# Crossed sums of pair 3 first, and two idle products on TensorE

## The chip, the core and the metric

The kernel runs on one core of a Trainium2 chip. The metric is device time in microseconds (us) of one execution; the median of several runs is compared. The core's engines run side by side and meet at semaphores: TensorE (PE in the rows, its weight loads PEld), VectorE (DVE), ScalarE (ACT), GpSimd (POOL), and SyncE (SP), which here only issues transfers.

## The reference

The input x has 8 images of 16 x 16 pixels with 64 channels. Two layers follow each other. The first is self-attention over the 256 pixels of an image, the second a depthwise 3 x 3 convolution in which the centre tap is replaced by adding the input itself:

```python
xf = x.reshape(b, n, c)                      # b 8, n 256, c 64
f, g, hh = xf @ Wf + bf, xf @ Wg + bg, xf @ Wh + bh
attn = softmax(einsum('bnd,bmd->bnm', g, f), axis=-1)
y = gamma * (einsum('bnm,bmc->bnc', attn, hh) @ Wo + bo) + xf
out = depthwise_conv(y, kernel * mask_of_centre) + y
```

Everything is float32, and every pixel of the output needs nine terms: y itself and eight shifted copies of y, each times one weight per channel.

## The kernel before

Channels lie on partitions. Two images make a pair, one on partitions 0 to 63, the other on 64 to 127; so there are four pairs (0 to 3), and each tile of a pair is 128 x 256. "Batch i" below is image i. All orders are written out by hand: each engine has one list of calls, and semaphores join the lists. There is no planner.

Attention, per batch: `score(i)` (TensorE, L437) makes the 256 x 256 scores in PSUM, `row_max(i)` (VectorE, L291) their maxima, `exponentiate(i)` (ScalarE, L237) the exponentials and their sums, `invert(i)` (VectorE, L296) the reciprocals, `normalise(i)` (GpSimd L188, for batch 6 ScalarE L244) the weights. `flip(i)` (TensorE, L449) transposes the weights in four products into `flip_bank[i % 2]`, and `keep_flip(i)` (VectorE L300 or ScalarE L248) copies them to SBUF. `make_values(q)` (L424) makes the values of two pairs at once, with Wh and Wo multiplied into one matrix ahead. `mix(j)` (TensorE, L464) applies the weights of pair j, and `residual(j)` (VectorE, L307) adds bias and x: that is y of the pair, in a padded tile.

Convolution, per pair, split over three engines. Eight outer taps are dealt out by tables. TensorE does some of them as products with diagonal matrices in `convolve(j)`: `STRAIGHT` taps (L485) add an image onto its own partitions, `CROSSED` taps (L486) onto the partitions of the other image of the pair, in another bank, so that four products, two images times straight and crossed, work in four quarters of the array beside each other. In float32 each such product is two passes in the trace. VectorE does the rest of the taps (`tap(j, n)`, L320), each a multiply and add that needs the one before. Then three things have to be added: VectorE's `acc`, the straight sums, and the crossed sums, whose halves are swapped.

For pairs 0 to 2 VectorE adds the straight sums to `acc` (`add_straight`, L327), ScalarE copies the crossed sums to their own halves (`uncross`, L252 and L253), GpSimd adds both (`add_crossed`, L194), and SyncE stores the pair (L163). For pair 3 VectorE does it alone, in three instructions: `add_straight(3)`, then `add_last_crossed(0)` and `(1)` (L334), one half each, into `result`; SyncE stores it (L165). SyncE's list holds the stores of pairs 0, 1, 2 and 3 in this order, each behind its wait.

Pairs 2 and 3 have three straight and three crossed taps on TensorE and two on VectorE; pairs 0 and 1 have two, two and four. `convolve(3)` is the last call in TensorE's list. The bank of its crossed sums is that of pair 0, the bank of its straight sums is `bank[7]`.

The kernel begins with seven bf16 products of a constant of ones, 512 columns each (L491), that no one reads; they run while the first loads are under way.

Of the kernel before, what the change touches and what calls it, by code (L numbers as in the profile page):

```python
# [34 lines left out]
ALU = mybir.AluOpType  # L35
# [3 lines left out]
P = 128  # L39
# [4 lines left out]
PAIR = P // C  # L44
PAIRS = B // PAIR
# [8 lines left out]
OUTER = [t for t in range(len(TAPS)) if t != CENTRE]  # L54
PE_DIAGS = 6
STRAIGHT = [(0, 1), (0, 1), (0, 1, 4), (0, 1, 4)]
CROSSED = [(2, 3), (2, 3), (2, 3, 5), (2, 3, 5)]
DVE_TAPS = [[t for n, t in enumerate(OUTER) if n not in STRAIGHT[j] + CROSSED[j]] for j in range(PAIRS)]
FLIPPED_BY_ACT = (3, 5, 6, 7)

# [15 lines left out]
def attention_then_depthwise(nc, x, pack_a, pack_b, out):  # L76
    with ExitStack() as ctx:  # L77
# [3 lines left out]
        def sem(name):  # L81
            return ctx.enter_context(nc.semaphore(name))
# [45 lines left out]
        pool_weights_set, act_weights_set = sem("pool_weights_set"), sem("act_weights_set")  # L128
        act_flipped, dve_flipped = sem("act_flipped"), sem("dve_flipped")
        mix_psum, y_set, conv_psum, conv_step = sem("mix_psum"), sem("y_set"), sem("conv_psum"), sem("conv_step")  # L130
        part_set, uncrossed_set = sem("part_set"), sem("uncrossed_set")
        result_set, last_set, stored = sem("result_set"), sem("last_set"), sem("stored")
        unit = nc.const_aps.tensor(1.0, [P, 512], BF16)

        def tap_view(j, t):
            dy, dx = TAPS[t]
            return y[:, j, dy:dy + ROWS, dx:dx + COLS]
# [4 lines left out]
        def straight(j):  # L142
            return mix_bank[j][:, N:2 * N]

        def crossed(j):
            return crossed_bank[j][:, 0:N]
# [9 lines left out]
        @block.sync  # L156
        def _(sp):
            first = AHEAD + QPAIRS * N
            sp.dma_start(wx[:, 0:first], x[:, 0:first]).then_inc(x_in[0], 16)
            sp.dma_start(wx[:, first:], x[:, first:]).then_inc(x_in[1], 16)  # L160
            for j in range(PAIRS - 1):
                sp.wait_ge(result_set, j + 1)
                sp.dma_start(out[:, j, :], result[:, j, :]).then_inc(stored, 16)  # L163
            sp.wait_ge(last_set, PAIR)
            sp.dma_start(out[:, PAIRS - 1, :], result[:, PAIRS - 1, :]).then_inc(stored, 16)  # L165
            sp.wait_ge(stored, 16 * PAIRS)

# [114 lines left out]
        def _(dve):  # L282
# [30 lines left out]
            def tap(j, n):  # L313

                if n == 0:
                    dve.wait_ge(y_set, j + 1)
                else:
                    dve.wait_ge(conv_step, done[j, n - 1])
                t = DVE_TAPS[j][n]
                nc.vector.scalar_tensor_tensor(acc[:, j], tap_view(j, t), pa[:, TAP + t:TAP + t + 1],  # L320
                                               acc[:, j] if n else tap_view(j, CENTRE), ALU.mult, ALU.add).then_inc(conv_step, 1)
                done[j, n] = len(done) + 1

            def add_straight(j):
                dve.wait_ge(conv_step, done[j, len(DVE_TAPS[j]) - 1])
                dve.wait_ge(conv_psum, j + 1)
                nc.vector.tensor_tensor(acc[:, j].rearrange("p r c -> p (r c)"), straight(j),  # L327
                                        acc[:, j].rearrange("p r c -> p (r c)"), ALU.add).then_inc(part_set, 1)

            def add_last_crossed(b):  # L330
                if b == 0:
                    dve.wait_ge(part_set, PAIRS)
                rows, other = slice(C * b, C * b + C), slice(C * (1 - b), C * (1 - b) + C)
                nc.vector.tensor_tensor(result[rows, PAIRS - 1, :], crossed(PAIRS - 1)[other],  # L334
                                        acc[rows, PAIRS - 1].rearrange("p r c -> p (r c)"), ALU.add).then_inc(last_set, 1)

            def value_bias():

# [46 lines left out]
            tap(2, 1)  # L385
            tap(3, 0)
            tap(3, 1)
            add_straight(2)
            add_straight(3)
            add_last_crossed(0)  # L390
            add_last_crossed(1)

        @block.tensor
        def _(pe):
# [21 lines left out]
            def make_values(q):  # L416
                if q == 0:
                    pe.wait_ge(wv_set, PAIR)
                    pe.wait_ge(bias_set, 1)
                    pe.wait_ge(split_set, 2)  # L420
                for j in range(QPAIRS):
                    for h in range(HALF):
                        at = N * j + P * h
                        last = nc.tensor.matmul(value_bank[q][:, at:at + P], xc[:, QPAIRS * q + j, P * h:P * h + P],  # L424
                                                wv[:].rearrange("p b c -> p (b c)"), start=True, stop=True)
                last.then_inc(value_psum, 1)

            def score(i):
# [8 lines left out]
                    last = nc.tensor.matmul(score_bank[i % 4][:, N * h:N * h + N], g[:, P * h:P * h + P], f, start=True, stop=True)  # L437
                last.then_inc(score_psum, 1)

            def flip(i):  # L440
                if i == 6:
                    pe.wait_ge(act_weights_set, 2)
                else:
                    pe.wait_ge(pool_weights_set, 2 * (i + 1 - (i > 6)))
                if i >= 2:
                    pe.wait_ge(*flipped_by(i - 2))
                for k in range(HALF):
                    for h in range(HALF):
                        last = nc.tensor.transpose(flip_bank[i % 2][:, N * k + P * h:N * k + P * h + P],  # L449
                                                   weights[:, i, h, P * k:P * k + P], ident[:])  # L450
                last.then_inc(flip_psum, 1)
# [16 lines left out]
            def convolve(j):  # L468
                pe.wait_ge(y_set, j + 1)
                if j == 0:  # L470
                    pe.wait_ge(tap_set, PE_DIAGS)
                    pe.wait_ge(exp_set, 2 * 5)
                elif j == 1:
                    pe.wait_ge(exp_set, 2 * 6)
                elif j == 2:
                    pe.wait_ge(exp_set, 2 * 7)
                else:
                    pe.wait_ge(uncrossed_set, 2)
                taps = len(STRAIGHT[j])
                for n in range(taps):  # L480
                    flags = {"start": n == 0, "stop": n == taps - 1}
                    direct, cross = STRAIGHT[j][n], CROSSED[j][n]
                    for b in range(PAIR):
                        rows, other = slice(C * b, C * b + C), slice(C * (1 - b), C * (1 - b) + C)
                        nc.tensor.matmul(straight(j)[rows], tap_diag[rows, direct, :], tap_view(j, OUTER[direct])[rows], **flags)  # L485
                        last = nc.tensor.matmul(crossed(j)[other], tap_diag[rows, cross, :], tap_view(j, OUTER[cross])[rows], **flags)  # L486
                last.then_inc(conv_psum, 1)


# [10 lines left out]
            score(2)  # L500
            make_values(0)
            make_values(1)
            score(3)
            score(4)
            score(5)
            pe.wait_ge(ident_set, 1)
            flip(0)
            flip(1)
            score(6)
            score(7)  # L510
# [52 lines left out]
```

## Time and profile before

| what | value |
|---|---|
| runs shown | 30.54, 30.2, 30.54 us; median 30.54 |
| the profiled execution | 30.2 us, of which span 28.5 us |
| busy, share of the span | TensorE 79%, weight loads 48%, VectorE 66%, ScalarE 62%, GpSimd 47% |
| mean granted clock of TensorE | 0.992 |
| lines with the largest share of the chain | L485 15%, L464 14%, L491 11%, L449 10%, L291 9% |
| SyncE's transfers out | 4 of 128 KB |

The span is the time from the first to the last instruction that the profiler saw; the time of the execution has 1.7 us around it. "Busy" is an average over stages with different bounds, and a busy engine need not be the one that sets the end. The chain is followed back from the last instruction, at each step to what released it; that is where a saving can show. Starts and durations in rows are us from the span's start, and those of matrix products overlap, since they are pipelined.

### The profile page before, as it was taken

The numbers are of one execution on the slowest core, as the hardware profiler recorded it, in microseconds if no ns is written. First come the engines' busy times: TensorE is split into PE (matmuls) and PEld (weight loads), VectorE is DVE, ScalarE is ACT, GpSimd is POOL, SyncE is SP. The second block draws the span as 40 slices with busy tenths as digits, with TensorE's granted clock in tenths as the row PEclk, the third lists the DMA queues.
The fourth block names the chain that finished last, engine by engine and source line by source line (L and its number), as shares of the span: only waits on it lengthen the run. The fifth ranks groups of instructions, "written<-read, shape, count | busy, mean of one in ns | idle before, by whom it ended". The sixth has DMA issues, their size and how long they took to land.

```text
span 28.5 us, 647 instructions
## 1 busy us (share of the span) xinstructions
PE 22.5 (79%) x223; PEld 13.6 (48%) x223; DVE 18.9 (66%) x47; ACT 17.7 (62%) x54; POOL 13.3 (47%) x32
## 2 busy tenths in 40 slices
PE   0899999949996997994999999999999999900000
PEld 0433234608994764654628577739563777200000
DVE  0000000395999959999999999999949999289000
ACT  0059503999699899999999999889930007200000
POOL 2899069800001999775959002970794000550000
PEclk9999999999999999999999999999999999999996
DMA  0047940000000000000000000000001520002250
GB/s 0 0 78 278 376 133 0 0 0 0 0 0 0 0 0 0 0 0 0 0 0 0 23 0 0 0 0 0 0 0 72 202 95 23 0 0 83 101 184 0
DMA packets 1090, 1.17 MB, mean 41 GB/s; under 512 B 256, under 2 KB 832, under 8 KB 1088
## 3 DMA queue, kind: packets, MB, share of 16 engines
q1 hardware_dynamic: 864, 1.08, 11.1%
q10 hardware_dynamic: 224, 0.06, 0.9%
q8 instruction: 2, 0.03, 0.5%
HBM read 0.62 MB, written 0.52 MB: 40 GB/s over the span
## 4 chain that ended last, share of the span: by engine, by line
PE 56%; DVE 21%; ACT 6%; POOL 3%; issue 3%; DVEq 2%; ACTq 0%
PE bank L485 15%; PE bank L464 14%; PE bank L491 11%; PE bank L449 10%; DVE neg_max L291 9%; DVE split L286 6%; ACT expd L237 4%; POOL weights L188 3%; PE bank L403 2%; DVE flipped L300 2%; ACT masked L218 2%; PE bank L437 2%; DVEq L77 2%; DVE acc L327 2%; DVE result L334 1%
## 5 line engine op out<-in xcount | busy, mean ns | idle before, releaser
L188 POOL TENSOR_SCALAR weights<-expd,inv_sum 128x256 f32<-128x256 f32 x14 | 7.0, 516 | 6.5 <-DVE inv_sum L296 6.5
L237 ACT ACTIVATE expd<-bank,neg_max 128x256 f32<-128x256 f32 x16 | 7.5, 490 | 0.4 <-DVE neg_max L291 0.3
L291 DVE TENSOR_REDUCE neg_max<-bank 128x2 f32<-128x512 f32 x8 | 5.3, 676 | 0.3 <-PE bank L437 0.3
L286 DVE SCALAR_TENSOR_TENSOR split<-bank,pa,masked 128x256 fp32r<-128x256 f32 x4 | 1.7, 477 | 5.4 <-ACT masked L218 5.4
L449 PE MATMUL bank<-ident,weights 128*128 128x128 f32 x32 | 4.7, 280 | 0.7 <-POOL weights L188 0.6
L485 PE MATMUL bank<-y,tap_diag 64*64 64x256 f32 x40 | 4.8, 380 | 0.0
L486 PE MATMUL bank<-y,tap_diag 64*64 64x256 f32 x40 | 4.8, 380 | 0.0
L449 PEld LDWEIGHTS bank<-ident,weights 128*128 128x128 f32 x32 | 3.4, 141 | 2.3 <-POOL weights L188 1.4
L464 PE MATMUL bank<-flipped,values 128*64 128x256 f32 x32 | 4.1, 387 | 0.2
L194 POOL TENSOR_TENSOR result<-uncrossed,acc 128x256 f32<-128x256 f32 x3 | 2.3, 785 | 3.9 <-ACT uncrossed L253 2.8
L491 PE MATMUL bank<-const-bfloat16-1.0 128*128 128x512 bf16 x7 | 3.1, 627 | 0.8 <-PEq L555 0.8
L320 DVE SCALAR_TENSOR_TENSOR acc<-y,pa,acc 128x256 f32<-128x256 f32 x8 | 3.6, 474 | 0.0
L237 ACT ACTIVATION_READ_ACCUMULATOR expd<-bank,neg_max 128x1 f32 x16 | 3.5, 219 | 0.0
L485 PEld LDWEIGHTS bank<-y,tap_diag 64*64 64x64 f32 x40 | 2.7, 132 | 1.6 <-DVE y L307 0.4
L218 ACT ACTIVATE masked<-bank,pa 128x256 fp32r<-128x256 f32 x4 | 2.0, 560 | 1.5 <-PE bank L403 1.5
L464 PEld LDWEIGHTS bank<-flipped,values 128*64 128x64 f32 x32 | 2.2, 136 | 1.5 <-issue 1.0
L252 ACT COPY uncrossed<-bank 64x256 f32<-64x256 f32 x3 | 1.1, 369 | 2.9 <-PE bank L486 2.7
L486 PEld LDWEIGHTS bank<-y,tap_diag 64*64 64x64 f32 x40 | 2.7, 132 | 0.0
L437 PE MATMUL bank<-split 32*128 32x256 f32 x16 | 2.2, 321 | 0.7 <-DVE split L286 0.7
L300 DVE COPY flipped<-bank 128x512 f32<-128x512 f32 x4 | 2.7, 674 | 0.0
L213 ACT ACT_TABLE_LOAD x1 | 1.3, 1283 | 1.8 <-PEq L555 1.8
L248 ACT COPY flipped<-bank 128x512 f32<-128x512 f32 x4 | 2.3, 590 | 0.0
(31 smaller groups left out, 25.8 us busy)
## 6 DMA issues: line engine op xcount, KB each, us to landing
out<-result SPq DMA_DIRECT2D x4, 128.0 KB, 1.7
wx<-ahead_x SPq DMA_DIRECT2D x1, 288.0 KB, 2.7
wx<-ahead_x SPq DMA_DIRECT2D x1, 256.0 KB, 3.0
pb<-pack_b ACTq DMA_DIRECT2D x1, 48.2 KB, 3.2
pa<-pack_a ACTq DMA_DIRECT2D x1, 8.5 KB, 2.8
```

The costliest lines, as they stand in the source:

```text
L188: nc.gpsimd.tensor_scalar(weights[:, i, h, :], expd[:, i, h, :], inv_sum[:, i, h:h + 1], 1.0, ALU.mult, ALU.mult).then_inc(pool_weights_se ...
L237: last = nc.scalar.activation(expd[:, i, h, :], score_bank[i % 4][:, N * h:N * h + N], ACT.Exp, bias=neg_max[:, i, h:h + 1], accum_out=row ...
L286: nc.vector.scalar_tensor_tensor(split[:, q, w, :], fg_bank[q][w][:, 0:N], pa[:, BF + w:BF + w + 1], masked[:, q, w, :].bitcast(F32), ALU. ...
L291: nc.vector.tensor_reduce(neg_max[:, i, :], score_bank[i % 4][:].rearrange("p (h m) -> p h m", h=HALF), AX_X, ALU.max, negate=True).then_i ...
L300: nc.vector.tensor_copy(flipped[:, i].rearrange("p h n -> p (h n)"), flip_bank[i % 2][:]).then_inc(dve_flipped, 1)
L320: nc.vector.scalar_tensor_tensor(acc[:, j], tap_view(j, t), pa[:, TAP + t:TAP + t + 1], acc[:, j] if n else tap_view(j, CENTRE), ALU.mult, ...
L437: last = nc.tensor.matmul(score_bank[i % 4][:, N * h:N * h + N], g[:, P * h:P * h + P], f, start=True, stop=True)
L449: last = nc.tensor.transpose(flip_bank[i % 2][:, N * k + P * h:N * k + P * h + P], weights[:, i, h, P * k:P * k + P], ident[:])
L464: last = nc.tensor.matmul(mixed(j)[C * b:C * b + C], values[:, j, k, b, :], flipped[:, PAIR * j + b, k, :], start=(k == 0), stop=(k == HAL ...
L485: nc.tensor.matmul(straight(j)[rows], tap_diag[rows, direct, :], tap_view(j, OUTER[direct])[rows], **flags)
L486: last = nc.tensor.matmul(crossed(j)[other], tap_diag[rows, cross, :], tap_view(j, OUTER[cross])[rows], **flags)
L491: nc.tensor.matmul(bank[0][:], unit[:, 0:P], unit, start=True, stop=True)
```

## The change

Three things. The table `CROSSED` loses its third tap in pair 3, which by the table's rule goes to VectorE as `tap(3, 2)`. `convolve` finishes the crossed sums of pair 3 with its second tap and signals that by a semaphore of its own (`last_cross_psum`), while the third tap has straight products alone; and VectorE adds first the two crossed halves into `acc`, then, in one instruction over both halves (`finish_last`), the straight sums into `result`. `add_straight(3)` is gone, `finish_last` stands last, and `tap(3, 2)` stands ahead of `add_straight(2)`. TensorE gets two idle products like those of the kernel's start, written to `flip_bank[1]`, where nobody reads them: one behind `make_values(1)`, ahead of `score(3)`, and one between `flip(0)` and `flip(1)`.

```diff
-CROSSED = [(2, 3), (2, 3), (2, 3, 5), (2, 3, 5)]
+CROSSED = [(2, 3), (2, 3), (2, 3, 5), (2, 3)]
...
-            sp.wait_ge(last_set, PAIR)
+            sp.wait_ge(last_set, 1)
...
             def add_last_crossed(b):
                 if b == 0:
-                    dve.wait_ge(part_set, PAIRS)
+                    dve.wait_ge(conv_step, done[PAIRS - 1, len(DVE_TAPS[PAIRS - 1]) - 1])
+                    dve.wait_ge(last_cross_psum, 1)
                 rows, other = slice(C * b, C * b + C), slice(C * (1 - b), C * (1 - b) + C)
-                nc.vector.tensor_tensor(result[rows, PAIRS - 1, :], crossed(PAIRS - 1)[other],
-                                        acc[rows, PAIRS - 1].rearrange("p r c -> p (r c)"), ALU.add).then_inc(last_set, 1)
+                nc.vector.tensor_tensor(acc[rows, PAIRS - 1].rearrange("p r c -> p (r c)"), crossed(PAIRS - 1)[other],
+                                        acc[rows, PAIRS - 1].rearrange("p r c -> p (r c)"), ALU.add).then_inc(last_cross_set, 1)
+
+            def finish_last():
+                dve.wait_ge(last_cross_set, PAIR)
+                dve.wait_ge(conv_psum, PAIRS)
+                nc.vector.tensor_tensor(result[:, PAIRS - 1, :], straight(PAIRS - 1),
+                                        acc[:, PAIRS - 1].rearrange("p r c -> p (r c)"), ALU.add).then_inc(last_set, 1)
...
             tap(3, 1)
+            tap(3, 2)
             add_straight(2)
-            add_straight(3)
             add_last_crossed(0)
             add_last_crossed(1)
+            finish_last()
...
+            def keep_warm(times):
+                for _ in range(times):
+                    nc.tensor.matmul(flip_bank[1][:], unit[:, 0:P], unit, start=True, stop=True)
...
+                        if n < len(CROSSED[j]):
+                            cross = CROSSED[j][n]
+                            last = nc.tensor.matmul(crossed(j)[other], tap_diag[rows, cross, :], tap_view(j, OUTER[cross])[rows],
+                                                    start=n == 0, stop=n == len(CROSSED[j]) - 1)
+                    if j == PAIRS - 1 and n == len(CROSSED[j]) - 1:
+                        last.then_inc(last_cross_psum, 1)
...
             make_values(1)
+            keep_warm(1)
             score(3)
...
             flip(0)
+            keep_warm(1)
             flip(1)
```

## Rows read from the trace of the kernel before

**Rows 1.** The page: the chain that ended last, share of the span by engine.
```profile
PE 56%; DVE 21%; ACT 6%; POOL 3%; issue 3%; DVEq 2%; ACTq 0%
```

**Rows 2.** The chain in order of time, where TensorE hands over: start, us, what.
```profile
24.87 0.05 PE bank L486
24.92 0.03 issue
```

**Rows 3.** The timeline's end, 23.0 to 26.7: start, us, engine, line, operation, [idle before].
```profile
23.01 0.48 DVE L320 SCALAR_TENSOR_TENSOR acc<-y,pa 128x256 f32<-128x256 f32 x1
23.52 0.48 DVE L320 SCALAR_TENSOR_TENSOR acc<-y,pa,acc 128x256 f32<-128x256 f32 x1
23.93 0.41 DVE L327 TENSOR_TENSOR acc<-bank,acc 128x256 f32<-128x256 f32 x1
...
24.55 0.73 POOL L194 TENSOR_TENSOR result<-uncrossed,acc 128x256 f32<-128x256 f32 x1 [2.85 <-ACT uncrossed L253]
25.01 0.42 DVE L327 TENSOR_TENSOR acc<-bank,acc 128x256 f32<-128x256 f32 x1 [0.67 <-PE bank L486]
25.30 0.33 SPq L163 DMA_DIRECT2D out<-result  x1
25.47 0.88 DVE L334 TENSOR_TENSOR result<-bank,acc 64x256 f32<-64x256 f32 x2
26.38 0.33 SPq L165 DMA_DIRECT2D out<-result  x1
```

**Rows 4.** The timeline of TensorE in `convolve(3)`: last product of two passes.
```profile
24.07 0.38 PE L486 MATMUL bank<-y,tap_diag 64*64 64x256 f32 x1
...
24.50 0.38 PE L486 MATMUL bank<-y,tap_diag 64*64 64x256 f32 x1
```

**Rows 5.** The timeline of VectorE and GpSimd, 19.6 to 20.3.
```profile
19.61 0.42 DVE L327 TENSOR_TENSOR acc<-bank,acc 128x256 f32<-128x256 f32 x1
19.95 0.47 DVE L320 SCALAR_TENSOR_TENSOR acc<-y,pa,acc 128x256 f32<-128x256 f32 x1
...
20.11 0.90 POOL L194 TENSOR_TENSOR result<-uncrossed,acc 128x256 f32<-128x256 f32 x1 [1.09 <-DVE acc L327]
```

**Rows 6.** Four lines by themselves: ns minimum, median, maximum; first and last start.
```profile
L334 DVE TENSOR_TENSOR result<-bank,acc x2: 419/422/426, 25.5 to 25.9; 64x256 f32<-64x256 f32 x2
...
L194 POOL TENSOR_TENSOR result<-uncrossed,acc x3: 727/730/897, 20.1 to 24.5; 128x256 f32<-128x256 f32 x3
...
L188 POOL TENSOR_SCALAR weights<-expd,inv_sum x14: 477/482/948, 9.1 to 18.5; 128x256 f32<-128x256 f32 x14
...
L449 PE MATMUL bank<-ident,weights x32: 272/273/330, 10.2 to 19.8; 128*128 128x128 f32 x32
```

**Rows 7.** The timeline of SyncE: loads of x, stores of pairs 0 and 1.
```profile
0.78 0.38 SPq L159 DMA_DIRECT2D wx<-ahead_x  x1
1.21 0.43 SPq L160 DMA_DIRECT2D wx<-ahead_x  x1
...
21.04 1.03 SPq L163 DMA_DIRECT2D out<-result  x2
```

**Rows 8.** The timeline of TensorE at the two places of the idle products.
```profile
9.12 1.06 PE L437 MATMUL bank<-split 32*128 32x256 f32 x6 [0.26 <-DVE split L286]
...
11.04 0.66 PE L449 MATMUL bank<-ident,weights 128*128 128x128 f32 x4 [0.19 <-POOL weights L188]
```

**Rows 9.** The chain in order of time, its first products.
```profile
0.82 3.15 PE bank L491 x7
```

**Rows 10.** Windows, 8 to 12: busy by engine, granted clock, DMA.
```profile
8.00:12.00 4.00, 3.50 (x26) 2.59 (x24) 3.63 (x11) 3.90 (x19) 2.78 (x6) 1.00 0.00 0
```

**Rows 11.** The timeline of VectorE behind `score(3)` and `flip(1)`.
```profile
9.68 0.67 DVE L291 TENSOR_REDUCE neg_max<-bank 128x2 f32<-128x512 f32 x1
...
10.72 0.17 DVE L296 RECIPROCAL inv_sum<-row_sum 128x2 f32<-128x2 f32 x1 [0.37 <-ACT expd L237]
...
12.06 0.67 DVE L300 COPY flipped<-bank 128x512 f32<-128x512 f32 x1
```

More of the change, by code:

```diff
@@ L130, in attention_then_depthwise @@
         mix_psum, y_set, conv_psum, conv_step = sem("mix_psum"), sem("y_set"), sem("conv_psum"), sem("conv_step")
+        last_cross_psum, last_cross_set = sem("last_cross_psum"), sem("last_cross_set")
         part_set, uncrossed_set = sem("part_set"), sem("uncrossed_set")
@@ L478, in convolve @@
                     pe.wait_ge(uncrossed_set, 2)
[L479 to L482, printed above, removed]
+                for n in range(len(STRAIGHT[j])):
                     for b in range(PAIR):
                         rows, other = slice(C * b, C * b + C), slice(C * (1 - b), C * (1 - b) + C)
-                        nc.tensor.matmul(straight(j)[rows], tap_diag[rows, direct, :], tap_view(j, OUTER[direct])[rows], **flags)
-                        last = nc.tensor.matmul(crossed(j)[other], tap_diag[rows, cross, :], tap_view(j, OUTER[cross])[rows], **flags)
+                        direct = STRAIGHT[j][n]
+                        last = nc.tensor.matmul(straight(j)[rows], tap_diag[rows, direct, :], tap_view(j, OUTER[direct])[rows],
+                                                start=n == 0, stop=n == len(STRAIGHT[j]) - 1)
+                        if n < len(CROSSED[j]):
[4 more added lines that the diff above has]
+                        last.then_inc(last_cross_psum, 1)
                 last.then_inc(conv_psum, 1)
```

## The prediction

> **What bounds the kernel now.** I read the page's chain shares first, then the end of the chain in order of time, then the queues around that end, and last the two places where TensorE gets an extra product. The profiled span is 28.5 us, and TensorE holds 56% of the chain, VectorE 21% [rows 1]. The last link of TensorE is the convolution of pair 3: its last products leave TensorE at 24.92, VectorE starts `add_straight(3)` at 25.01, the two crossed additions follow at 25.47 and take 0.88 together, and SyncE issues the last store at 26.38 [rows 2, 3]. The tail that the change touches is thus 1.46 us, from 24.92 to 26.38: three VectorE instructions in a row behind one TensorE product. Ahead of it VectorE stands idle for 0.67 us, waiting for that product [rows 3]. The change fills this idle time. What follows the last store's issue is not touched.
>
> **Part 1, the order of pair 3.** TensorE first. The products of a tap go out four at a time, straight and crossed of both batches, in two passes: the one that starts at 24.07 is the last of the second tap, the one at 24.50 the last of the third [rows 4]. Between them lie two passes of about 0.215 each. The change drops the two crossed products of the third tap; the two straight ones still need both passes. Since four ran beside each other in the time of one, dropping two shortens nothing that I can see; I take TensorE's end as unchanged, 24.92 (bounds: unchanged, or 0.43 earlier, worth nothing as shown below). What does move is the time at which the crossed sums are whole: 24.07 + 0.38 = 24.45 instead of 24.50 + 0.38 = 24.88, at VectorE after the 0.13 that lies between 24.88 and 25.01: 24.58.
>
> VectorE then has this queue, each start worked out from a spacing in [rows 3]:
> - `tap(3, 2)`, new: it depends on `tap(3, 1)` as that one depends on `tap(3, 0)`, 23.01 to 23.52, so 0.51 later: 24.03.
> - `add_straight(2)`: independent of the tap before it, 23.52 to 23.93 is 0.41, so 24.44, ending 24.86 (it ended at 24.34).
> - first crossed addition: its sums are there at 24.58, so it waits for nothing but VectorE. The spacing behind `add_straight(2)` is the unknown. Lower bound 0.34, from an addition to the next independent tap, 19.61 to 19.95 [rows 5]. Upper bound 0.46, the spacing of the two crossed additions, which wait for nothing between them: 25.47 + 0.88 - 0.42 = 25.93 for the second [rows 3, 6]. I take 0.46, since that row is itself a crossed addition behind another instruction: 24.90.
> - second crossed addition: 0.46 later by the same row, 25.36.
> - `finish_last`: waits for both, as the first crossed addition waited for `add_straight(3)`, 25.01 to 25.47: 0.46 later, 25.82; 0.42 long, as `add_straight(3)`: 26.24. Its other wait, for the straight sums, is over by 25.01 as now, so TensorE leaves the chain's last link to VectorE.
> - SyncE issues 0.03 later, as now (26.35 to 26.38): 26.27.
>
> So the store leaves 0.11 us earlier (0.23 with the 0.34 spacing). In short: VectorE gives 0.67 of idle time and gets a tap of 0.51 and nearly the same three additions.
>
> The Trainium skill, "VectorE: DVE Perf Modes", section "Two Vector instructions with no wait between them", says that an instruction starts only after all earlier ones have finished when an input or output begins in another group of 32 partitions than that of the instruction before in the same memory. By that rule both crossed additions are held and the sum is the 0.11; the 0.34 row, whose operands all begin at partition 0, would give 0.23. The trace agrees where it can: 0.46 between instructions of 0.42 in the one place, 0.34 in the other.
>
> **What is queued behind.** `add_straight(2)` ends 0.52 later, and GpSimd's `add_crossed(2)` waits for it. It starts at 24.55 now, released by ScalarE [rows 3]; later at 24.86 + 0.08 (19.61 + 0.42 = 20.03 to 20.11 [rows 5]) = 24.94. It runs 0.73, in the worst row 0.90 [rows 6]: it ends at 25.67 to 25.84. SyncE issues the third store 0.02 later and is busy 0.33 with it [rows 3], so SyncE's queue is free at 26.02 to 26.19, before 26.27. The store of pair 2 is then 0.58 ahead of the last one, where it is 1.08 ahead today. The nearest row for two stores close together are those of pairs 0 and 1, issued 0.69 apart (two issues take 1.03, one 0.34 [rows 3, 7]). I take no collision; the bound is that 0.11, the part of 0.69 that is missing, is added and the gain gone. ScalarE's `uncross(2)` and the first three pairs are not touched.
>
> **Part 2, the idle products.** One goes between `make_values(1)` and `score(3)`, where TensorE is idle for 0.26, waiting for the split on VectorE; the other between `flip(0)` and `flip(1)`, where it idles for 0.19, waiting for GpSimd [rows 8]. The price of one: the seven at the start take 3.15 us, 0.45 each [rows 9]; 512 columns in that time is the pace of the lower clock level, 1.2 GHz. At 2.4 GHz my estimate is half, 0.22. From 8 to 12 us the granted clock is 1.00 [rows 10], and all 32 transposes from 10.2 to 19.8 take 0.27 to 0.33 [rows 6], no two levels among them; so 0.22: nothing at the first place, 0.03 at the second. With 0.45 they would make `score(3)` late by 0.19 and `flip(1)` by 0.26. Cover: behind `score(3)`, VectorE's maximum of batch 3 runs at 9.68 to 10.35 and then idles 0.37 for ScalarE [rows 11]; `flip(1)` is done at 11.04 + 0.66 = 11.70 and VectorE copies it at 12.06, 0.36 later, since it is busy with `flip(0)` until then. Both covers hold even at 0.45; if they were gone, the second product would cost 0.03 to 0.26. A gain is excluded in this execution, for the clock stands at 1.00 already. Cost taken: 0.
>
> **The sum.** The profiled execution took 30.20: a span of 28.5 and 1.7 around it. 30.20 - 0.11 = 30.09. It is the fastest of the three runs, whose median is 30.54; the two slower ones are 0.34 above it, and no row tells why. I carry the same 0.11 to the median: **30.43 us**, 0.4% less.
>
> **Rivals.**
> 1. The crossed addition isn't held behind `add_straight(2)`, or the later ones start sooner: gain 0.23, 30.31. For it: the 0.34 row. Against it: the pair of crossed additions itself. Chance 0.12.
> 2. The idle products hold up the clock in executions like the two of 30.54. If the 0.34 is a stretch at 1.2 GHz later than 8.9 us, and they prevent it, the time is 30.54 - 0.34 - 0.11 = 30.09. For it: the spread, and TensorE's waits at just these places. Against it: the profiled execution keeps 1.00 there without them, and the start offers another cause: its seven products run at the lower pace, a later rise of the clock would slow the projections behind them, and no product at 8.9 mends that. The same time would come out if the runs after merely fall like the 30.20. Chance 0.19, of which 0.07 goes below 29.93, should the clock give back more than the spread shows.
> 3. Slower: GpSimd's `add_crossed(2)` is kept waiting by VectorE's crossed additions, which now run right beside it, and the last store queues on SyncE behind the third. The price: one `L188` instruction beside the taps took 0.95 instead of 0.48 [rows 6], 0.47 more; with that the addition takes 1.20, ends at 26.14, the third store is issued at 26.16, and the last one 0.43 behind it (the spacing of the two loads of x [rows 7]) at 26.59: 0.21 later than now, 30.75. It decides from 0.99 on: 24.94 + 0.99 + 0.02 + 0.43 = 26.38. Against it: today's third addition ran beside `add_straight(3)`, also an addition out of PSUM, and took 0.73. Chance 0.09, of which 0.03 is above 31.15, if the last store's packets are slowed too.
> 4. My forecast: 0.60, its own range 30.30 to 30.58 (a gain of 0.24 to a loss of 0.04, with the bound of the store).
>
> **Range and chances.** 30.03 to 30.62: it takes in the forecast, rival 1 and the part of rival 2 at 30.09, and leaves out the 0.07 below, rival 3's 0.09 and a little of the forecast's spread. Faster by over 2% (below 29.93) 0.08, within 2% 0.89, slower (above 31.15) 0.03; about 2% is what a measurement of this kernel can tell from no change.
>
> **What would show it.** In the profile after: TensorE's last product near 24.9 as before; VectorE without its 0.67 of idle time, the first crossed addition 0.46 behind `add_straight(2)`, and `finish_last` near 25.82; the store issued near 26.27; `L194`'s third instruction at 0.73; the chain's end through VectorE alone; the idle products inside the waits at 8.9 and 10.9, the flips' copies at the same times. I am wrong if the idle products show up in the chain, if the third store's issue ends later than `finish_last`, or if anything before 22 us moves at all.

## The result, and the profile after

The changed kernel took 30.98 us (median of 6 executions, 30.62 to 31.29) against 30.54 for the kernel before on the same chip: a ratio of 1.022 with an interval of 1.014 to 1.030. The forecast was 30.43 with a range of 30.03 to 30.62; it is wrong, and on the wrong side. The ratio leaves out executions that lie more than 1.5% above the fastest of their kernel; its interval lies on both sides of 2%, so it doesn't tell whether the kernel is slower by that much.

The profiled execution took 30.62 us: a span of 28.73 and 1.89 around it. Before it was 30.20: 28.46 and 1.74. So 0.27 of the 0.42 lie inside the span and 0.15 outside, where no row of the profile stands.

Inside the span, the tail first. The timeline of the changed kernel from `residual(3)` (L308) on, VectorE, GpSimd and SyncE; start, us, engine, line, operation:

```profile
22.57 0.48 DVE L308 SCALAR_TENSOR_TENSOR y<-bank,bias_y,wx 128x256 f32<-128x256 f32 x1
...
23.87 1.01 DVE L321 SCALAR_TENSOR_TENSOR acc<-y,pa,acc 128x256 f32<-128x256 f32 x2
24.80 0.41 DVE L328 TENSOR_TENSOR acc<-bank,acc 128x256 f32<-128x256 f32 x1
25.24 0.88 DVE L336 TENSOR_TENSOR acc<-bank,acc 64x256 f32<-64x256 f32 x2
26.15 0.42 DVE L342 TENSOR_TENSOR result<-bank,acc 128x256 f32<-128x256 f32 x1
...
25.29 0.72 POOL L195 TENSOR_TENSOR result<-uncrossed,acc 128x256 f32<-128x256 f32 x1 [3.24 <-DVE acc L328]
...
26.04 0.33 SPq L164 DMA_DIRECT2D out<-result  x1
26.60 0.33 SPq L166 DMA_DIRECT2D out<-result  x1
```

This is the tail that [rows 3] show for the kernel before. VectorE's 0.67 us of idle time in front of its first addition of pair 3 is gone: the two taps (L321, the second of them new) end at 24.88, and `add_straight(2)`, the crossed additions and `finish_last` follow without a gap. From the start of `residual(3)` to the last store's issue it is 26.60 - 22.57 = 4.03 us. The kernel before needed 4.16 (its `residual(3)` started at 22.22, its store was issued at 26.38). The tail saves 0.13; the forecast was 0.11.

The page's chain says the same, by engine (shares of the span):

```profile
PE 44%; DVE 30%; issue 7%; ACT 6%; POOL 3%; DVEq 0%; ACTq 0%
```

TensorE went from 56% to 44% and VectorE from 21% to 30% [rows 1]: the chain's end now runs through VectorE from `residual(2)` to `finish_last`, and no product of `convolve(3)` is on it.

But all of this happens 0.35 us later than before (22.57 against 22.22). Where that comes from is seen in the chain in order of time, at its start. First the changed kernel, then the kernel before; start, us, what:

```profile
0.82 3.15 PE bank L508 x7
3.97 1.05 PE bank L412 x8
...
5.11 0.57 ACT masked L219
```

```profile
3.96 0.71 PE bank L403 x8
...
4.76 0.57 ACT masked L218
```

Behind the same seven idle products, the same eight passes of the first projection took 1.05 us instead of 0.71. TensorE still ran at its lower clock when they began: the rise, which the trace records, came 4.88 us from the span's start in this execution and 4.13 in the profile before. Nothing that the change touches has run by then. ScalarE's first mask starts at 5.11 instead of 4.76, and those 0.35 us stay to the end.

The idle products, TensorE's timeline of the changed kernel at the two places:

```profile
9.05 0.38 PE L451 MATMUL bank<-const-bfloat16-1.0 128*128 128x512 bf16 x1
9.48 1.05 PE L446 MATMUL bank<-split 32*128 32x256 f32 x6
...
11.04 0.38 PE L451 MATMUL bank<-const-bfloat16-1.0 128*128 128x512 bf16 x1
11.40 0.44 PE L462 MATMUL bank<-ident,weights 128*128 128x128 f32 x2
```

With the 0.35 taken off, `score(3)` starts at 9.13 (9.12 in [rows 8]) and `flip(1)` at 11.05 (11.04). Both products lie inside waits that were there anyway.

### The profile page after: what moved, and what is told of

It is laid out like the page before. It is cut to its first block, busy times and chain, and to the rows that moved or that the text cites. A ratio compares the mean times of both kernels' runs of the same rounds, so it can differ in the third digit from the quotient of the medians.

```text
span 28.7 us, 645 instructions
## 1 busy us (share of the span) xinstructions
PE 23.3 (81%) x221; PEld 13.8 (48%) x221; DVE 19.4 (68%) x48; ACT 17.6 (61%) x54; POOL 13.3 (46%) x32
## 4 chain that ended last, share of the span: by engine, by line
PE 44%; DVE 30%; issue 7%; ACT 6%; POOL 3%; DVEq 0%; ACTq 0%
PE bank L477 11%; PE bank L508 11%; PE bank L462 10%; DVE neg_max L292 9%; DVE acc L321 6%; PE bank L496 6%; DVE split L287 6%; PE bank L412 4%; ACT expd L238 4%; POOL weights L189 3%; DVE y L308 3%; DVE flipped L301 2%; ACT masked L219 2%; PE bank L446 2%; DVE acc L336 2%
## 5 line engine op out<-in xcount | busy, mean ns | idle before, releaser
L496 PE MATMUL bank<-y,tap_diag 64*64 64x256 f32 x40 | 4.8, 380 | 0.0
L500 PE MATMUL bank<-y,tap_diag 64*64 64x256 f32 x36 | 4.3, 381 | 0.0
L321 DVE SCALAR_TENSOR_TENSOR acc<-y,pa,acc 128x256 f32<-128x256 f32 x9 | 4.1, 474 | 0.1
```

The source lines that it names most:

```text
L496: last = nc.tensor.matmul(straight(j)[rows], tap_diag[rows, direct, :], tap_view(j, OUTER[direct])[rows], start=n == 0, stop=n == len(STRA ...
```

## The experiments

Below, "the time outside" is an execution's time less its span. The spans of single executions are kept to 0.1 us, so a single time outside is good to 0.05; where a profile gives the span to the hundredth, that is used.

Theory A was that the 0.35 is chance, and the change saves its 0.12. Rivals were that the idle products cost the 2% (B), or that the new tail costs it in a way that one profile doesn't show (C).

**The kernel before, unchanged.**

> The kernel before, unchanged, as a second kernel beside itself. Theory A (the 0.35 us by which the changed kernel's profile is late at the convolution comes from where the clock's rise falls in an execution, whatever the kernel): ratio 1.00 within 0.01, single executions spread over 0.3 us or more (30.2 to 30.9), and a profile in which the projection behind the first products (L403, 0.71 us in the first profile) takes anything from 0.7 to 1.1 us. Theory B (the changed kernel is late by what it does): spread no wider than 0.15 us around 30.5 and a projection of 0.7 as before.

Measured: 30.76 (six executions, 30.01 to 31.65); the other side of the comparison, the same kernel, 30.80 (18 executions, 30.17 to 31.93). The profile's chain at the start, then VectorE's `residual(3)` and SyncE's last store:

```profile
3.96 1.05 PE bank L403 x8
...
5.11 0.57 ACT masked L218
```

```profile
22.61 0.48 DVE L307 SCALAR_TENSOR_TENSOR y<-bank,bias_y,wx 128x256 f32<-128x256 f32 x1
...
26.77 0.33 SPq L165 DMA_DIRECT2D out<-result  x1
```

The unchanged kernel has the slow projection too, and its first mask starts at 5.11, to the hundredth where the changed kernel's does. So the late front is the execution's, not the change's. This profile is the fair partner of the changed kernel's: with the same start it issues its last store at 26.77, again 4.16 us after the start of `residual(3)`, and the changed kernel at 26.60. And its span is 28.86 against 28.73: inside the span the change is 0.13 faster.

**The two idle products alone.**

```diff
             make_values(1)
+            keep_warm(1)
             score(3)
...
             flip(0)
+            keep_warm(1)
             flip(1)
```

> The kernel before plus the two idle products, its tail as before. Theory A (they are hidden and the clock's rise is chance): 30.5, ratio 1.00 within 0.01, the products inside the waits at about 9 and 11 us from the span's start. Theory B (the idle products cost the 2%): 30.9 to 31.0, ratio near 1.02. Theory C (the new tail costs it): 30.5.

Measured: 30.82, beside 30.80 for the kernel before; 1.70 to 1.79 outside the span in all six executions, as before. B falls. The products stand in the waits, the next ones close behind them:

```profile
9.39 0.38 PE L442 MATMUL bank<-const-bfloat16-1.0 128*128 128x512 bf16 x1
9.79 1.05 PE L437 MATMUL bank<-split 32*128 32x256 f32 x6
...
11.35 0.38 PE L442 MATMUL bank<-const-bfloat16-1.0 128*128 128x512 bf16 x1
11.70 0.55 PE L453 MATMUL bank<-ident,weights 128*128 128x128 f32 x3
```

**The new tail alone**, the changed kernel without its two `keep_warm(1)`.

> The changed kernel without its two idle products: crossed sums first, nothing else. Theory A: 0.12 us less than before, 30.4, ratio 0.996. Theory B (the idle products cost the 2%): the same 0.12 less, 30.4. Theory C (the new order of pair 3 costs it, in a way the profile of one execution doesn't show): 30.9 to 31.0, ratio near 1.02.

Measured: 30.85 (12 executions), ratio 1.007 (1.002 to 1.012). A and B miss; C's size isn't reached either. What it shows stands outside the rows: the time outside the span is 1.74 to 2.38, 2.04 in the median, while the 86 executions of the kernel before that ran beside these experiments have 1.68 to 1.85. And its profile shows a second thing, in SyncE's waits (engine, line, what it waited for, us, times, longest):

```profile
SPq L77 <- DMA out<-result: 2.2, 1, 2.2
```

That is SyncE's wait for the last store to land. It is 1.4 in the changed kernel's profile and in the one of the kernel before. The store was issued early, at 26.02, and landed 0.8 late.

**The changed kernel once more.**

> The changed kernel as it is, once more, on the chip of the other three. Theory A: the first comparison's 1.02 was the chance of where the clock's rise fell; now 30.4 and a ratio of 0.996 within 0.01, with executions that spread as those of the kernel before. Theories B and C: the ratio stays near 1.02, time 30.9 to 31.0.

Measured: 31.09 (30.77 to 31.18), ratio 1.021 (1.014 to 1.028), and in five of six executions 1.87 to 2.88 outside the span. This time the clock rose early, the profiled span was only 28.25, and yet the execution took 31.18. So A's second half falls: the slowness isn't only chance, part of it is outside the span. The twelve executions of the changed kernel have a mean of 2.06 outside the span, the kernel before 1.74.

**What lies behind the span.** The trace also keeps the transfers that it marks as instructions. Those with 16 KB I take for TensorE's, whose list is by far the longest (223 products and as many weight loads by the page, against 32 to 54 instructions on the other engines); those with 8 KB are on another queue and lie, in every profile, some 8 to 11 us ahead of the span and behind its end, with none in between. For which engine they are is not recorded. The page counts the first kind alone, in its third part: before and after,

```profile
q8 instruction: 2, 0.03, 0.5%
```

```profile
q8 instruction: 1, 0.02, 0.2%
```

and read past the span's end, the records of the profiled executions are these (us from the span's start):

```
kernel          span    outside   16 KB at        8 KB behind the span
before          28.46   1.74      15.98, 23.69    29.52
before_again    28.86   1.73      14.19, 24.25    29.91
idle_only       29.13   1.76      13.80, 24.54    30.21
tail_only       28.91   1.73      15.87, 26.12    29.99
after           28.73   1.89      13.49           29.78, 30.60
after_again     28.25   2.93      13.08, 30.55    29.31, 30.13
```

The kernel before has a second 16 KB transfer under its last products. In the changed kernel it is missing there, and in one execution it comes 2.3 us behind the span, the execution with 2.93 outside. With the new tail alone it comes at 26.12 and lasts to 27.00, among the packets of the last two stores, and the last store is the one that landed 0.8 late. In that trace nearly all packets of the two stores are through by 27.35; the last of them go out one after another until 28.06, as if one of the 16 DMA engines had been held up (the records don't name the engine). And the changed kernel has a second 8 KB transfer behind the span.

The change makes TensorE's list shorter or longer by its parts (products and weight loads by the pages: before 446, idle products alone 450, tail alone 438, both 442) and VectorE's longer by two (one more that computes, 48 against 47, and one that only waits; with the waits the traces have 59 records of VectorE against 57). Theory D: TensorE's list became too short to fetch the next block in time. Rival E: the two new semaphores, or something else of the tail. The Trainium skill, "Runtime: NRT & Kernel Launch", section "Instruction fetch mechanics", says that each engine's sequencer fetches its instructions in 16 KiB blocks by a DMA queue of its own, and that crossing into the next block is mostly hidden. The records of 16 KB agree on the size and stand on a queue of their own (q8), those of 8 KB are half of it; the store that landed 0.8 late is a case that isn't hidden.

**Two more semaphores, nothing else**: pair 3's last product and its first addition signal on semaphores of their own, and the waits for them change alike (one of four such lines is shown).

```diff
...
-                last.then_inc(conv_psum, 1)
+                last.then_inc(last_cross_psum if j == PAIRS - 1 else conv_psum, 1)
```

> The kernel before with two more semaphores: pair 3's straight sums and VectorE's first addition of pair 3 signal on semaphores of their own instead of counting on; TensorE's instructions as before (446). Theory D: time outside the span 1.75, ratio 1.00. Theory E: 2.0 or more, ratio 1.01 or above.

Measured: 30.86, the kernel before 30.86; outside the span 1.69 to 1.77. The semaphores cost nothing.

**The old tail with a shorter TensorE list**: the third crossed tap of pair 3 is left out, and so is its part of the output.

```diff
-                        last = nc.tensor.matmul(crossed(j)[other], tap_diag[rows, cross, :], tap_view(j, OUTER[cross])[rows], **flags)
...
+                        if j < PAIRS - 1 or n < 2:
+                            last = nc.tensor.matmul(crossed(j)[other], tap_diag[rows, cross, :], tap_view(j, OUTER[cross])[rows],
+                                                    start=n == 0, stop=n == (1 if j == PAIRS - 1 else taps - 1))
```

> The kernel before without the third crossed tap of pair 3 (two products, eight instructions fewer: 438 products and weight loads; this part of the output is left out), its tail and its semaphores as before. Theory D: time outside the span 2.0 or more, as in the kernel with the new tail alone; ratio 1.01. Theory E: outside the span 1.75, ratio 1.00.

Measured: 31.36, with 1.74, 1.86, 2.04, 2.39, 2.52 and 2.60 outside the span. The kernel before never had more than 1.85. A shorter TensorE list alone, with old tail, old semaphores and VectorE's old list, lengthens the time outside the span, in four of six executions to 2.0 or more. That is D's expectation, and more. Where the transfer came in those four isn't on record: the profiled execution is the one with 1.74, and has it at 25.17.

**The new tail with TensorE's list filled up**: four idle products of 128 columns behind `convolve(3)`, where TensorE has nothing left to do.

```diff
             convolve(3)
+            for _ in range(4):
+                nc.tensor.matmul(flip_bank[1][:, 0:P], unit[:, 0:P], unit[:, 0:P], start=True, stop=True)
```

> The new tail without the early idle products, and four idle bf16 products of 128 columns behind the last product of TensorE's list, where the engine has nothing left to do (eight instructions: TensorE then issues as many as in the kernel before, 446 products and weight loads instead of 438). Theory D (TensorE's list became shorter, so the 16 KB instruction transfer that the kernel before had at about 24 us, under its last products, comes later, and the execution waits for it behind the span): the transfer is back near 24 to 25 us, the time outside the span is back from about 2.05 to 1.75, and the time is 0.12 below before: 30.4, ratio 0.996. Theory E (the two new semaphores, or something else of the tail, cost it): the time outside the span stays at 2.0 or more, ratio 1.007.

**The changed kernel filled up**, the same with two.

> The changed kernel with two idle products behind TensorE's last one (446 products and weight loads, as before, instead of 442). Theory D: time outside the span 1.75 instead of 1.9 to 2.9, an instruction transfer near 24 us, ratio 0.996. Theory E: outside the span 2.0 or more, ratio 1.02 as the changed kernel had.

Measured: 30.83 (beside 30.86) and 31.04; outside the span 1.68 to 2.13 and 1.71 to 2.18, five of six at 1.93 or above in each. In the first the 16 KB transfer is back at 24.53, and still the time outside is 2.09 in that very execution, with two 8 KB transfers behind the span. In the second it isn't back. D alone falls: something else adds some 0.25. Theory F: VectorE's list too.

**The kernel before with VectorE's list longer by two**: four waits that are long over, in VectorE's idle time. In the trace they are two instructions more (59 records against 57), as some stand with others in one.

```diff
             add_straight(2)
+            dve.wait_ge(pa_in, 16)
+            dve.wait_ge(ones_set, 1)
+            dve.wait_ge(tap_set, 1)
+            dve.wait_ge(wv_zero, 1)
             add_straight(3)
```

> The kernel before with four waits that are long over put in front of add_straight(3), where VectorE is idle: two more instructions in VectorE's list, as many as the change adds; TensorE's list as before. Theory F (what matters is the length of the engines' lists, VectorE's as well as TensorE's, through instruction transfers at the end of the execution): time outside the span 1.9 or more instead of 1.75, ratio 1.005 to 1.01. Theory D (TensorE's list alone): outside the span 1.75, ratio 1.00. Span as before by both.

Measured: 31.01 against 30.83; five of six executions at 1.90 to 2.02 outside the span, and the second 8 KB transfer is there. The spans (28.9 to 29.2, one 30.1) are those of the kernel before. This is the cleanest of the runs: nothing in the kernel is computed differently, nothing is late in the span, and it costs 0.19 by the medians outside (1.94 against 1.75). Its ratio, 1.025 (1.012 to 1.037), is larger than that, but rests on few executions, none of which had the clock's early rise.

**The other way round**: the new tail with four idle products at TensorE's end, and VectorE's list cut to its old length by leaving out three waits that other waits imply. Then the changed kernel with two idle products at the end, and with none, with the same cut.

```diff
...
-                if j == 0:
-                    dve.wait_ge(pads_set, 1)
-                    dve.wait_ge(bias_set, 1)
...
-            dve.wait_ge(pa_in, 16)
 
             split_low(0, 0)
```

> The new tail, four idle products behind TensorE's last one, and VectorE's list cut by two instructions: three waits whose event is implied by a later wait are gone (the one for pack_a at the start, those for the pads and for the bias ahead of the first residual). Both lists are now as long as before. Theory F: time outside the span 1.75, span 0.12 less than before, ratio 0.996. Theory D: it falls, since the same TensorE list with two more VectorE instructions had 1.7 to 2.1. If outside the span stays near 2.05, neither list's length is the cause and something of the tail itself is.

> The changed kernel with both early idle products, two more behind TensorE's last product and VectorE's list cut by the same two instructions: lists as long as before. Theory F: outside the span 1.75, ratio 0.996. If the cause lies in the tail itself: outside the span 2.0, ratio 1.02.

> The changed kernel with VectorE's list cut by the same two instructions and TensorE's left four instructions short. Theory F: between, 1.75 to 2.3 outside the span, as the shortened kernel before had (1.74 to 2.60). Theory that VectorE's list alone matters: 1.75. If the cause lies in the tail itself: 2.0.

Measured: the new tail with both lists as long as before has 1.70 to 1.83 outside the span in all of 12 executions, and a median of 30.51 beside 30.83. Its ratio of 1.0045 (0.999 to 1.010) compares a few of each kernel only; a gain is not shown by it. What is shown is that the tail itself costs nothing outside the span. VectorE and SyncE at its end:

```profile
22.51 0.48 DVE L305 SCALAR_TENSOR_TENSOR y<-bank,bias_y,wx 128x256 f32<-128x256 f32 x1
...
26.10 0.42 DVE L339 TENSOR_TENSOR result<-bank,acc 128x256 f32<-128x256 f32 x1
```

```profile
26.55 0.33 SPq L166 DMA_DIRECT2D out<-result  x1
```

4.04 us from `residual(3)` to the store, as in the changed kernel. The changed kernel with VectorE's list cut has 30.79: ten of 12 executions at 1.69 to 1.85 outside, two at 2.51 and 2.53. So VectorE's part is gone and a rare one is left, which I put down to TensorE's list. With two products at the end as well it is 1.69 to 1.92, but still no 16 KB transfer near 24 us, and three executions have spans of 29.2 to 29.5. Equal length was not enough there.

**More at TensorE's end**: four and eight idle products, with VectorE's list cut. (By the pages these lists hold 450 and 458 products and weight loads; the expectations' counts are four too high.)

> The changed kernel with both early idle products, VectorE's list cut to its old length, and four idle products behind TensorE's last one: 454 products and weight loads, as the kernel with the two early products alone, whose second 16 KB instruction transfer came at 24.5 us. Theory F1 (the length of TensorE's list decides when that transfer comes): the transfer is at 24 to 25 us, the time outside the span 1.70 to 1.85 in all executions, no span lengthened by a late store; median about 0.1 to 0.15 below before, 30.7. Theory F2 (the position of the early products decides it, since the five kernels with both parts lacked it): no transfer near 24 us, outside the span up to 1.9 or with single executions above 2.4. By either theory no execution with a granted clock of 0.94, of which the kernel before has one in four.

> The same with eight idle products behind TensorE's last one (462 products and weight loads, more than any kernel so far). Theory F1: the transfer at 24 to 25 us or earlier, outside the span 1.70 to 1.85, median 30.7, as with four. Theory F2: no transfer near 24 us, single executions above 31 from a late store or from 2.4 outside the span.

Measured: the transfer is back, at 24.52 and 23.86; outside the span 1.69 to 1.78 and 1.70 to 1.87; medians 30.78 and 30.50, the kernel before 30.61. By the transfer and the time outside, F1 holds for these two. The median of the first is 0.17 above the kernel before and not 0.1 to 0.15 below as expected: all its six executions have a granted clock of 1.00, so a late rise (see below). F1 doesn't say why 446 are enough in the kernel before and not in the changed kernel.

**Are the two costs separate?** Eight products at TensorE's end, with VectorE's list longer and cut.

> The changed kernel with eight idle products behind TensorE's last one and VectorE's list as the change left it, two instructions longer than before. If the two costs behind the span are separate: the 16 KB transfer at 24 us, no execution above 2.4 outside the span, but a second 8 KB instruction transfer behind the span and 1.9 to 2.1 outside it in most executions; median 0.2 above the same kernel with VectorE's list cut. If a longer TensorE list heals both: 1.70 to 1.85 outside.

> The same with VectorE's list cut to its old length, on the chip of the other: outside the span 1.70 to 1.87, one 8 KB transfer behind the span, no execution at a granted clock of 0.94, spans of 28.2 to 29.1 by where the clock rises; median 30.5 to 30.7, 0.2 below the other, and the mean of the executions below that of the kernel before.

Measured: 1.94 to 2.08 outside the span in 13 executions with the longer VectorE list, 1.78 to 1.88 in 12 with the cut one; two 8 KB transfers behind the span and one; nothing above 2.1 in either. They are separate: 0.17 between the medians (2.01 and 1.84). The kernel before has 1.73 on that chip, so the eight products at TensorE's end seem to add 0.1 of their own, and no run says by what. The medians of the times, 30.75 and 30.86, stand the other way round and not as expected, since the clock happened to rise early in more executions of the first; ratios 1.003 (0.996 to 1.010) and 1.011 (1.004 to 1.018).

The records of these runs, VectorE's by their number, the time and the rest as above:

```
kernel          VectorE  time    outside   16 KB at        8 KB behind the span
before_dve2     59       30.90   1.92      14.30, 24.39    30.13, 30.86
tail_pad4       59       31.13   2.09      14.44, 24.53    30.10, 30.90
tail_pad4_dve   57       30.41   1.74      14.48, 23.95    29.72
after_pad8      59       31.08   2.03      13.79, 24.50    30.09, 30.91
after_pad8_cut  57       30.89   1.84      13.82, 24.54    30.10
```

Over all profiles: with VectorE's longer list, six of seven have a second 8 KB transfer behind the span; with the old length none of eleven. More than 1.87 outside the span: 49 of 55 executions with the longer list; with the old length, and TensorE's transfer in time, 1 of 140. More than 2.3: 8 of 54 where TensorE's list was short (or where the transfer was missing near 24 us), none of 165 elsewhere.

What these runs show is that the lengths of the lists change the time outside the span; that the execution waits for these very transfers is inferred. Counted from the span's start, the second 8 KB transfer ends when the execution's time is over already in five of the six profiles that have it (`before_dve2`: from 30.86 to 31.20, the time is 30.90), and so does the 16 KB one of `after_again` (30.55 to 31.48, the time is 31.18). It isn't shown either that the added time lies behind the span and not ahead of it. Against the length of the whole program as the cause speaks that neither the two early products alone nor the eight at TensorE's end bring a second 8 KB transfer, though TensorE's list is then longer than before by up to 12 products and weight loads. Of VectorE's list only two lengths were run.

## Why the prediction was wrong

**Part 1, the order of pair 3: right in its steps.** Shifted by the 0.35 of the front, `add_straight(2)` was forecast at 24.79 and came at 24.80, the crossed additions at 25.25 and 25.71 and came at 25.24 and 25.70 (25.24 + 0.88 - 0.42); `finish_last` 26.17 and 26.15; the last store 26.62 and 26.60. TensorE's end is unchanged, as assumed: its last products end at 25.21 (24.61 + 0.60), forecast with the shift 25.23. The choice between 0.34 and 0.46 behind `add_straight(2)` fell rightly: it is 0.44, and 0.46 between the crossed additions. So by the Trainium skill's rule in "VectorE: DVE Perf Modes", both are held; the trace agrees with it at both places now. Rival 1 falls.

**What is queued behind: right.** GpSimd's `add_crossed(2)` started at 25.29 (forecast 24.94 + 0.35) and took 0.72 beside VectorE's crossed additions. SyncE issued the third store at 26.04 and was free long before the last. Rival 3, the slower one, is not what made it slower.

**Part 2, the idle products: right that they cost nothing.** 30.82 against 30.80, and they lie in the waits.

**The sum: here it failed, at the term "1.7 around it".** I took the time outside the span over as a constant, and wrote that what follows the last store's issue is not touched. It is a term of its own, and the change moves it: a mean of 2.06 over 12 executions instead of 1.74. I read the lengths of the engines' lists in the diff and costed them only by what the instructions do in the span; the runs show that they count outside it too. About 0.2 is VectorE's two more instructions (0.19, 0.17 and, between the two filled-up tails, 0.27). The rest I put down to TensorE's list, four short: rarely, but then some 0.8 or more (one of the twelve executions has 2.88; with VectorE's list cut two of twelve have 2.5). Against that stand the 0.13 of the tail: net 0.19 slower, or 0.6%.

**Carrying it to the median failed too.** I wrote that no row tells why two executions were 0.34 above the profiled one. The row of the first projection does (0.71 or 1.05 us), but only beside a second profile. The kernel before, in the 86 executions beside the later experiments, has a median of 30.79, so the three runs shown were low by luck. The changed kernel's twelve have 31.07: 1.009 of the kernel before, 1.001 to 1.017 when both are drawn anew at random (by the means 1.005, 1.000 to 1.010), against 1.022 in the first comparison. The 2% is thus in part what is shown above and in part where the clock rose in few executions. The profiles of the kernels with the old tail show how far that reaches: with the rise at 3.85 us from the span's start the span is 28.38 (`before_sems`), with 4.13 28.46, with 5.12 28.86, with 5.32 28.98 (`before_dve2`), with 6.25 29.13 (`idle_only`). The late ones, from 5.12 on, have a mean granted clock of 1.00. Nine of the changed kernel's twelve executions have that, but 35 of 92 of the kernel before. Among these alone the means are 30.97 and 30.77: 0.19 slower, as the sum above has it.

**Rival 2 had a true mechanism and the wrong size.** The idle products do hold up the clock, in executions that the profile before didn't show, but not in those of 30.54, and so not in the median (the section after next): in the later runs, executions of 30.5 to 30.6 have a mean granted clock of 0.997 to 1.00, so no such stretch.

What stays open: what the execution waits for outside the span, and what sets the moment of TensorE's second 16 KB transfer. Lists of 446 have it near 24 us in the kernel before and in the filled-up new tail, and not in the changed kernel filled up to 446; at 450 and 458 all have it. That the late spans of 29.2 to 29.7 in some executions of the short lists are stores that landed late is seen in one profile (`tail_only`) and inferred for the others.

## What to carry to other kernels

The time outside the span is a term of the sum. Before an edit that adds or removes instructions is costed at nothing, look at how many instruction transfers the page counts, when they come, and what a list that ends a few instructions earlier or later does to the last of them; then compare the time outside the span over many executions, which for the kernel before was steady to 0.1 us either way and told more than the medians. And a profile's front must be matched before two tails are compared: the same eight passes at 0.71 or 1.05 us shifted everything behind them by 0.35.

## What the runs showed of the hardware

Two instructions that only wait, placed in idle time of VectorE, cost 0.19 us outside the span (medians 1.94 and 1.75), where no row of the profile stands.

TensorE's clock falls in the middle of some executions without the idle products. The profile of the kernel with the third crossed tap left out has one; its windows (busy time by engine, then the granted clock, the third figure from the end):

```profile
11.00:12.00 1.00, 0.81 (x7) 0.57 (x7) 0.63 (x3) 1.00 (x5) 1.00 (x3) 1.00 0.00 0
12.00:13.00 1.00, 1.00 (x9) 0.65 (x8) 1.00 (x4) 1.00 (x6) 0.68 (x3) 0.89 0.00 0
13.00:14.00 1.00, 1.00 (x5) 0.68 (x6) 1.00 (x3) 1.00 (x4) 0.83 (x2) 0.50 0.00 0
...
16.00:17.00 1.00, 1.00 (x12) 0.62 (x10) 0.33 (x1) 1.00 (x7) 0.39 (x1) 0.90 0.00 0
```

From 12.8 to 16.2 TensorE runs at 1.2 GHz, though it was busy for 0.81 and 1.00 of the two stretches around the fall. The span is 29.9, and the mean granted clock 0.942. Of the 140 executions of kernels without the two early idle products 34 have a mean clock of 0.93 to 0.94, with spans of 29.9 to 30.7; of the 79 with them none has. That they all fell in the same way is inferred, as only this one has a profile. What the products are worth isn't shown: the three filled-up kernels with VectorE's list cut took 30.66 in the mean of 24 executions, the kernel before beside them, on the same chip, 30.79 (33 executions), a ratio of 0.996 with 0.988 to 1.003 when both are drawn anew, and their medians, 30.73 and 30.61, stand the other way round.
